# The second attention's query product in two-byte halves

**Trace summary.** One profiled execution on the slowest core, in us unless ns is written; L12 is line 12 of the kernel. 1 busy time (PEld: TensorE's weight loads), 2 busy tenths in 40 slices (PEclk: granted clock), 3 DMA queues, 4 the chain that ended last, 5 costly groups with the idle time before them and its releaser, 6 DMA issues.

```text
span 480.9 us, 7585 instructions
## 1 busy us (share of the span) xinstructions
PE 396.8 (83%) x2630; PEld 251.1 (52%) x2630; DVE 367.7 (76%) x754; ACT 328.2 (68%) x470; POOL 138.7 (29%) x120
## 2 busy tenths in 40 slices
PE   2999899399999829926979978999999998749954
PEld 2888788245444314415767744455655554424344
DVE  3889858657679987997876696878898882466987
ACT  4848488766648866957656667777777778329960
POOL 2111399330007786510211113501110100004626
PEclk9999999789999969977999999999999999759979
DMA  8930101441000000000044102221022000000005
GB/s 258 348 94 0 45 0 41 135 120 41 23 3 0 0 0 1 0 0 1 7 124 134 44 23 60 52 67 52 20 63 65 1 0 1 0 0 1 1 1 175
DMA packets 35071, 24.08 MB, mean 50 GB/s; under 512 B 3552, under 2 KB 34400, under 8 KB 34912
## 3 DMA queue, kind: packets, MB, share of 16 engines
q1 hardware_dynamic: 34464, 23.67, 16.5%
q10 hardware_dynamic: 576, 0.00, 0.1%
HBM read 17.37 MB, written 6.29 MB: 49 GB/s over the span
## 4 chain that ended last, share of the span: by engine, by line
PE 47%; DVE 32%; ACT 9%; issue 7%; DMA 2%; SPq 1%; POOL 1%; DVEq 0%; ACTq 0%; POOLq 0%
PE PS L1465 9%; PE PS L1606 6%; PE PS L1557 5%; DVE GU L796 5%; PE PS L1594 4%; PE PS L1534 4%; PE PS L1627 3%; PE PS L1333 3%; PE PS L1379 3%; PE PS L1361 2%; DVE gmx L950 2%; DVE gmx L701 2%; DVE gmx L711 2%; DVE GU L753 2%; DVE GU L706 2%
## 5 line engine op out<-in xcount | busy, mean ns | idle before, releaser
L796 DVE TENSOR_REDUCE GU<-PS 128x2 f32<-128x512 f32 x128 | 81.9, 681 | 20.2 <-PE PS L1557 18.9
L1465 PE MATMUL PS<-KQ,W 128*128 128x512 f16 x396 | 92.2, 393 | 4.1 <-ACT GU L1169 2.3
L1256 ACT ACTIVATE GU<-PS 128x512 f32<-128x512 f32 x128 | 73.5, 597 | 24.8 <-PE PS L1594 23.1
L1465 PEld LDWEIGHTS PS<-KQ,W 128*128 128x128 f16 x396 | 39.0, 101 | 53.0 <-issue 6.1
L371 POOL TENSOR_TENSOR brstd<-bvare,half 128x2 f32<-128x2 f32 x16 | 12.0, 747 | 171.5 <-DVE bvare L867 107.4
L1557 PE MATMUL PS<-GU 96*128 96x512 f16 x128 | 46.4, 386 | 13.6 <-DVE GU L796 6.9
L1005 ACT ACTIVATE GU<-PS 128x512 f32<-128x512 f32 (+1 forms) x64 | 40.0, 656 | 23.8 <-PE PS L1465 13.4
L1594 PE MATMUL PS<-GU 128*128 128x256 f16 x256 | 48.3, 273 | 1.9 <-ACT GU L1256 1.5
L1534 PE MATMUL PS<-W,GU 128*128 128x256 f16 x288 | 34.3, 281 | 4.6 <-DVEq L770 4.6
L432 POOL TENSOR_TENSOR GU<-GU 128x1024 int32<-128x1024 int32 x12 | 28.0, 2358 | 32.7 <-DVE GU L706 32.7
L1606 PE MATMUL PS<-GU 128*32 128x256 f32 x512 | 34.1, 385 | 0.0
(11 more groups left out here) (209 smaller groups left out, 857.5 us busy)
## 6 DMA issues: line engine op xcount, KB each, us to landing
GU<-k_scratch SPq DMA_DIRECT2D x48, 64.0 KB, 2.5
GU<-q_scratch SPq DMA_DIRECT2D x24, 128.0 KB, 2.6
k_scratch<-KQ SPq DMA_DIRECT2D x4, 512.0 KB, 5.4
q_scratch<-KQ SPq DMA_DIRECT2D x32, 64.0 KB, 1.7
out<-H SPq DMA_DIRECT2D x16, 128.0 KB, 1.8
GU<-in_ctx SPq DMA_DIRECT2D x4, 256.0 KB, 3.5
GU<-in_mask_BxS_ik SPq DMA_DIRECT2D x1, 1024.0 KB, 7.7
ui<-in_ctx SPq DMA_DIRECT2D x4, 256.0 KB, 6.1
```

The costliest lines, as they stand in the source:

```text
L796: dve.tensor_reduce(NMX[:, c, 2 * u:2 * u + 2], bank(at + c).rearrange("p (e k) -> p e k", e=2), AX.X, ALU.max, negate=True).then_inc(s_(" ...
L1256: act.activation(PT[:, u, e].rearrange("p c q -> p (c q)"), bank(2 + e), ACT.Exp).then_inc(s_("pt_ready"), 1)
L1465: last = mm(out_, W0[:, n, wz, d * 768 + j * P:d * 768 + j * P + P], XT[xz][:, d, TW * c:TW * c + TW], start=(e == 0 and d == 0), stop=(e ...
```

**Timings so far.**

- median of 3 runs: 482.15 us (478.93 to 482.18)
- profiled execution: its time, its span: 482.79 us, 480.9 us
- PE, PEld busy: 396.8 us (83%), 251.1 us (52%)
- DVE busy: 367.7 us (76%)
- ACT busy: 328.2 us (68%)
- POOL busy: 138.7 us (29%)
- L1550 (project), PE: 64 matmuls of 128x256 four-byte columns, 16.3 us busy
- L1534 (down), PE: 288 matmuls of 128x256 two-byte columns, 34.3 us busy

**Reference program.**

```python
x = x + tanh(g_xattn[0]) * attention0(layernorm(x), ctx, mask)
x = x + tanh(g_ffn[0]) * ffn0(layernorm(x))      # ends in o @ lpbq_dequant(w_down).T
x = x + tanh(g_xattn[1]) * attention1(layernorm(x), ctx, ctx)
x = x + tanh(g_ffn[1]) * ffn1(layernorm(x))

def attention1(q, k, v):                         # 16 heads of 16
    Q = q @ Wq.T + bq                            # the product of the change
    K = k @ Wk.T + bk
    V = v @ Wv.T + bv
    P = softmax(Q_h @ K_h.T)                     # no factor on the scores
    return concat(P @ V_h) @ Wo.T + bo
```

**Change tried.** The copies of the turned weight and of the turned query go into two-byte buffers; VectorE subtracts that copy from PSUM and keeps the rest in two bytes as a low half. The product is made as high by high, low weight by high query, and high weight by low query. ScalarE's copy of the query waits for the product two batches back, TensorE's product waits for the low half, and the streams of VectorE get the eight subtractions and that of the weight.

```diff
--- before.py
+++ after.py
@@ -205,7 +205,8 @@
         KS = gu(3072, 6144, F16).rearrange("p (z u e k) -> p z u e k", z=3, u=PAIRS, e=2)
         QS = gu(9216, 3072, F16).rearrange("p (z u q) -> p z u q", z=3, u=PAIRS)
         QN = by_slot(H[:, :, :].rearrange("p t d -> p (t d)")[:, 1536:2560], QT)
-        QTr = by_slot(H[:, :, :].rearrange("p t d -> p (t d)")[:, 2560:3584], DC)
+        QTr = H[:, :, :].rearrange("p t d -> p (t d)")[:, 2560:3584].bitcast(F16).rearrange("p (z h n) -> p z h n", z=2, h=2)
+        WQ = AT[:, 0].rearrange("p c d -> p (c d)").bitcast(F16).rearrange("p (z n) -> p z n", z=2)
         OT = gu(12288, 1024).rearrange("p (g q) -> p g q", g=4)
         ON = gu(13312, 512).rearrange("p (c d) -> p c d", c=QT)
         ONT = gu(13824, 512).rearrange("p (c d) -> p c d", c=DC)
@@ -582,6 +583,8 @@
                     block_scales()
                 if i == 3:
                     out_bias()
+                    dve.wait_ge(s_("attw_sb"), 3)
+                    dve.tensor_tensor(WQ[:, 1], bank(0), WQ[:, 0], ALU.subtract).then_inc(s_("attw_sb"), 1)
                 for p in range(2):
                     b = 2 * i + p
                     dve.wait_ge(s_("kh_ready"), b + 1)
@@ -783,6 +786,11 @@
                     dve.wait_ge(s_("qt_ps"), b - 1)
                 batch_norm("q", lambda c: QN[:, b % 2, c:c + 1], b, b % 2).then_inc(s_("qn_ready"), 1)
 
+            def turned_low(b):
+
+                dve.wait_ge(s_("qt_sb"), b + 1)
+                dve.tensor_tensor(QTr[:, b % 2, 1], bank(4 + b % 2), QTr[:, b % 2, 0], ALU.subtract).then_inc(s_("qt_low"), 1)
+
             def query_low(b):
                 dve.wait_ge(s_("qh_ready"), b + 1)
                 for g in range(DC):
@@ -814,22 +822,28 @@
             query_norm(0)
             residual(1)
             o_parts(5)
+            turned_low(0)
             query_norm(1)
             residual(2)
             o_parts(6)
+            turned_low(1)
             vc.step(dve.memset(MN[:, :, :], 0.0))
             dve.sem_inc(s_("sm_free"), 2)
             query_norm(2)
             query_low(0)
             residual(3)
             o_parts(7)
+            turned_low(2)
             for b in range(4, B):
                 first_maxima(b, 0)
                 query_norm(b - 1)
                 query_low(b - 3)
                 residual(b)
+                if b < B - 1:
+                    turned_low(b - 1)
                 first_maxima(b, 1)
             max_parts(0)
+            turned_low(B - 2)
             batch_variance("q", B - 1, 1)
             query_low(B - 3)
 
@@ -887,6 +901,8 @@
                         query_norm(B - 1)
                     if queries and h == 3:
                         query_low(B - 2)
+                    if queries and h == 4:
+                        turned_low(B - 1)
                     if queries and h == 9:
                         query_low(B - 1)
                     for what in VECTOR_SIDE.get(h, ()):
@@ -1073,7 +1089,8 @@
                     act.wait_ge(s_("pt_ps"), 2 * i + p + 1)
                     cp(pT[:, p].rearrange("p c d -> p (c d)"), bank(4 * p + 2)).then_inc(s_("pt_sb"), 1)
                 if i == 3:
-                    place_attention(0, 0, 3)
+                    act.wait_ge(s_("attw_ps"), 3)
+                    cp(WQ[:, 0], bank(0)).then_inc(s_("attw_sb"), 1)
                     place_attention(3, 1, 4)
                     w0_cast(1)
                 for p in range(2):
@@ -1201,7 +1218,9 @@
             def place_query(b):
 
                 act.wait_ge(s_("qt_ps"), b + 1)
-                cp(QTr[:, b % 2].rearrange("p c d -> p (c d)"), bank(4 + b % 2)).then_inc(s_("qt_sb"), 1)
+                if b >= 2:
+                    act.wait_ge(s_("q_ps"), b - 1)
+                cp(QTr[:, b % 2, 0], bank(4 + b % 2)).then_inc(s_("qt_sb"), 1)
 
             def query_high(b):
 
@@ -1424,7 +1443,7 @@
                     pe.wait_ge(s_("w0_parts"), n + 1)
                 turned_weights(bank16(W0_BANKS[j]), WHL[:, n, z], n, q).then_inc(s_("w0_ps"), 1)
 
-            pe.wait_ge(s_("attw_sb"), 4)
+            pe.wait_ge(s_("attw_sb"), 5)
             for j in range(4):
                 w0_group(j)
             pe.wait_ge(s_("w0_placed"), 2)
@@ -1542,12 +1561,15 @@
 
             def project(b):
 
-                pe.wait_ge(s_("qt_sb"), b + 1)
+                pe.wait_ge(s_("qt_low"), b + 1)
                 if b >= 2:
                     pe.wait_ge(s_("q_parts"), b - 1)
                 for g in range(DC):
-                    for c in range(DC):
-                        last = mm(bank(7 - b % 2)[:, g * S:g * S + S], AT[:, 0, c, g * P:g * P + P], QTr[:, b % 2, c], start=(c == 0), stop=(c == DC - 1))
+                    n = 0
+                    for wz, xz in ((0, 0), (1, 0), (0, 1)):
+                        for c in range(DC):
+                            last = mm(bank(7 - b % 2)[:, g * S:g * S + S], WQ[:, wz, c * D + g * P:c * D + g * P + P], QTr[:, b % 2, xz, c * S:c * S + S], start=(n == 0), stop=(n == 5))
+                            n += 1
                 last.then_inc(s_("q_ps"), 1)
 
             def smax(b, n, slot, at=0):
```

**Outcome.** Change in run time: +0.57%.

| | before | after |
|---|---|---|
| median of 16 runs each | 480.99 us (478.31 to 483.31) | 483.54 us (481.08 to 486.67) |
| ratio, 95% interval | | 1.0057 (1.0031 to 1.0082) |
| profiled execution: its time, its span | 482.79 us, 480.9 us | 482.28 us, 480.5 us |

The change costs 0.57%, about 2.7 us (1.5 to 3.9). It is slower by more than its uncertainty, and by less than 1%.

What follows compares the result with a forecast made beforehand. No single engine bounds the stage: its chain of waits alternates between TensorE and VectorE, with transfers in its middle. +1.5 +0.8 +0.5 +0.4 -1.3 -0.3 = +1.6 us, from 482.15 to 483.7 us, range 479.5 to 487.0.

Steps and rivals of the forecast that it cites:

- A product becomes 0.43 us shorter: Each project's 12 two-byte matmuls take 1.31 us, 0.43 us less per batch; projects 0, 1, 3 and 4 lose it waiting.
- A subtraction takes 0.75 us: Each of eight VectorE subtractions over 128x512 from PSUM was taken at 0.75 us, like the residual of that size.
- Two of them between the statistics and the row maxima of a step: Subtractions for queries 4 and 5 stand on the chain between statistics and maxima: +1.5 us.
- The first one: Subtraction ahead of query_norm(1) delays the turned query ScalarE copies before clearing the stack: +0.8 us at TensorE's stack wait.
- The last one, in the attention of batch 0: Last query subtraction, where VectorE's maxima are partly on the chain, costs some 0.5 us.
- The weight's subtraction: Outside the stage, one weight copy gets a subtraction on VectorE: +0.4 us.
- Gains of 1.3 us in projects 5, 6 and 7 and 0.3 us in project 2: Projects 5 to 7, on the chain, give back 0.43 us each, 1.3 us; project 2, after the stack's wait, some 0.3.
- The strongest way to the other side: VectorE's additions all fall into its idle time and eight projects keep 3.4 us: 478.8 us; faster by over 1%: 0.05.

**Why the prediction was right.**

The main cause of the 2.7 us is that five of VectorE's eight subtractions were put ahead of something that the chain waits for. With the same eight subtractions still made, but these five moved behind it, the kernel took 478.14 us against 481.26 us, ratio 0.9953 (0.9926 to 0.9981); as changed it was 1.0057 (1.0031 to 1.0082). With no query subtraction at all (the query's low half is then missing from the product) it was 0.9906. So without the subtractions the faster products are worth some 4.5 us; the subtractions as placed cost some 7.3 us on top of these products, and about 5 us of that is place.

The two effects do not simply add. Beside the old four-byte products the same subtractions at the same places cost 4.2 us (2.8 to 5.5) and not 7.3, and with them in place the faster products gave only 1.4 us (1.0057 against 1.0087, uncertainty some 1.8 us). A shorter product helps little where TensorE then waits for VectorE.

The prediction said 483.7 us, +1.6 us, and within 1%; measured were 483.54 us and +2.7 us (1.5 to 3.9). In these terms the stack is the query's halves as they come back from DRAM in the layout that the score products read; project b is the query product of batch b, residual b its residual; and a step goes from one batch's residual to the next one's. Term by term:

- A product becomes 0.43 us shorter, and this brings nothing in projects 3 and 4, behind which TensorE waits for VectorE. Right: without the query's subtractions the steps from residual 5 to 6 and from 6 to 7, which hold these two projects, were 7.95 us, as before. A product took 1.48 us instead of 1.89 us on the timeline, and from residual 7 to the first scores of attention 0 the kernel needed 6.39 us instead of 6.81. In the trace a four-byte product of 256 columns is two records, 0.435 us in all, which is four times the 0.109 us of a two-byte one; the 8 matmuls counted per project are such records, of four products. The Trainium skill, FP8 and Floating Point Precision, section TensorE Precision Notes, lists "True FP32: 4 passes through PE array"; the trace agrees.
- A subtraction takes 0.75 us, by the residual of that size. It took 0.69 us. The Trainium skill, VectorE: DVE Perf Modes, section "The TRN2 errata", gives (N+151)/0.96 ns for a four-byte two-tensor addition, 691 ns at N = 512; the trace agrees, for this PSUM operand too (679 to 693 ns).
- Two of them between the statistics and the row maxima of a step, +1.5 us. The mechanism was right, the size is 1.2 us: the step from residual 5 to 6 went from 7.95 to 8.55 us, so did the next, and with these two alone put behind the maxima both went back to 7.95 us. That kernel took 480.69 us against 481.11 us.
- The first one delays ScalarE's clearing of the stack's buffers and the transfers behind it, +0.8 us. Its direction fits, its path was incomplete. The clearing did start 0.6 us later. But the store also waits for the low half of query 0, 0.5 us in the kernel after, and two subtractions stand ahead of that one. With both moved, the first store was issued 0.6 us and the stack was there 1.7 us earlier in the profile, and the kernel took 482.08 us against 481.26 us, ratio 1.0023 (1.0000 to 1.0046); by the times this is not clear of the 1.0057. In the profile pair of before and after the delay cannot be seen: issue and transfers vary by more than that (below).
- The last one, in the attention of batch 0, costs 0.5 us. This is the step that was mis-sized. It looked at VectorE's maxima and left out that project 7 itself waits for the subtraction, behind a low half and a maximum in VectorE's stream. TensorE idled 1.37 us there, and from the first scores to the scores behind project 7 it took 9.50 us instead of 8.20, in spite of the two shorter products: 1.3 us net, about 2.2 us without the 0.43 us that each product gained. With it moved ahead of that low half, the wait was 0.71 us.
- The weight's subtraction, +0.4 us: nothing. Products on both sides of it stand the same 0.25 us earlier than in the kernel before.
- Gains of 1.3 us in projects 5, 6 and 7 and 0.3 us in project 2: by the size of one product about right as the kernel stands. As the worth of the fast product by itself they were too small: without the subtractions it gave 4.5 us (2.8 to 6.2). Two terms are missing. The stack was there 2.5 us earlier than before in the profile, 0.8 us of it ahead of the first store's issue and 1.7 us in the transfers; why is open. And the clock: TensorE waits for the stack, and in the kernels before and after it idled 2.9 and 2.6 us and got 1.2 GHz for the next project; without the subtractions it idled 1.3 us, stayed at 2.4 GHz, and project 2 took 1.47 us instead of 2.77. The Trainium skill, TensorE: Matmul & The Clock Gate, section "What's actually happening", tells of a gate between two clocks that follows how busy TensorE has been; the trace agrees.

That the total came out so near is partly luck: the terms of 1.5 and 0.4 us were too large, the one of 0.5 us much too small. And 483.7 met 483.54 so closely because the sum was added to 482.15 us, a median of 3 runs, where 16 gave 480.99: the base was 1.2 us too high and the change 1.1 us too small. The strongest way to the other side, that VectorE's work falls into idle time, is what moving it made true in part: 2.3 us under the kernel before.

How far the times alone go: with the two subtractions behind the row maxima the kernel is 2.7 us under the changed one, with an uncertainty of some 1.8; with these two and the last one moved 3.7 us (480.48 us against 481.11 us, ratio 0.9981); with all five 5.0 us. What the last one adds, 1.0 us, and the first two, 1.6 us alone or 1.3 us on top of the other three, is less than or about its uncertainty; these steps are shown singly by the traces alone. And the two behind the maxima brought 2.7 us by the times, where the trace shows 1.2; the rest is within the uncertainty.

**What to carry to other kernels.**

Work that is moved from one engine to another is priced by its place in the other's stream: find for each insertion the next operation behind it that somebody waits for, and put it behind that one, as long as its own reader is later. A new wait on a product needs its own line in the sum, since all that stands ahead of it in the producer's stream is now ahead of the product. Near a wait for transfers, a microsecond more or less of idle time of TensorE can be worth another 1.3 us through the clock: project 2 took 2.77 us at the lower one and 1.47 us at the upper.

**What the runs showed of the hardware.**

- The clock fell after waits that did not leave TensorE idle for long. Single idles of 1.96 to 2.94 us ahead of project 2 were each followed by a stretch at 1.2 GHz, 1.26 and 0.65 us were not. In all four kernels with moved subtractions it also fell at project 6 or 7 (2.13 to 2.69 us instead of 1.48), and there in none of the other four. With only the early two moved, this was at project 7 after an idle of 1.37 us and several short ones (0.83 granted over 285 to 295 us, against 1.00 in the kernel after with the same wait). So these profiles lost there part of what the moves gained. What decided it there is open.
- Six equal issues of key loads on SyncE's queue took from 2.70 us (no query subtraction) to 3.99 us (subtractions with four-byte products), 3.61 before and 2.71 after, one look each. The two kernels with four-byte products had the two longest, before with one single issue of 1.33 us where most take 0.43; whether that is more than chance is open. The first query's stack came 6.7 to 8.5 us after its first store was issued. One profile pair could not show a delay of half a microsecond in this stretch.
